# Reciprocal deviations of the layer norms by one GpSimd power instruction instead of eleven VectorE steps

### Which function is being tuned?

```python
def _layernorm(x, axis=-1, eps=1e-05):
    m = jnp.mean(x, axis=axis, keepdims=True)
    v = jnp.var(x, axis=axis, keepdims=True)
    return (x - m) / jnp.sqrt(v + eps)

x = x + attention(_layernorm(x), Wq, Wk, Wv, Wo)          # 16 heads of 8, window 64
x = x + experts(_layernorm(x), w_router, w1, w2, bias)    # top 2 of 8, capacity 2048 rows
```

### Which lines change?

The first three steps (`LN_SHORT` counts them and the mark of the statistics) stay on VectorE, in halves (2, 0) and (2, 1). The eleven others leave it: GpSimd raises the variances to the power of -0.5 in one `tensor_tensor`, behind its send in half (3, 0) (for the first sequence behind half (2, 1)), and VectorE waits for it in half (3, 1) (first: (3, 0)), where it does the closing operations that stood in (4, 0). The norms ahead of the loop and behind it keep all their steps.

```diff
+LN_SHORT = 4
+        minus_half = sb("minus_half", [P, 2 * TILES])
...
+            def deviations(b):
+
+                hi = 2 * TILES if 0 < b and b + 2 < BATCH else TILES
+                if b == 0:
+                    pool.wait_ge(c_half, 1)
+                    hi = 2 * TILES
+                pool.wait_ge(d_ln, LN_STEPS + LN_SHORT * (b + 1))
+                if b > 1:
+                    pool.wait_ge(s_xn2, 2 * (b - 1))
+                pool.tensor_tensor(out=rs_y[:, 0:hi], in0=veps[:, 0:hi], in1=minus_half[:, 0:hi],
+                                   op=ALU.pow).then_inc(p_rs, 1)
...
                     if not (first or second):
                         sends(b, t, half)
+                    if (t, half) == ((2, 1) if first else (3, 0)):
+                        deviations(b)
...
             late_constants()
+            pool.memset(minus_half[:, :], -0.5).then_inc(c_half, 1)
...
-                steps = {(2, 0): (1, 3), (2, 1): (3, 6), (3, 0): (6, 10), (3, 1): (10, 13), (4, 0): (13, LN_STEPS)}
+                steps = {(2, 0): (1, 3), (2, 1): (3, LN_SHORT)}
                 if first:
-                    steps = {(2, 0): (1, 4), (2, 1): (4, 9), (3, 0): (9, LN_STEPS)}
+                    steps = {(2, 0): (1, LN_SHORT)}
                 if (t, half) in steps:
-                    if (t, half) == (2, 1) and not first:
-                        dve.wait_ge(s_xn2, 2 * (b - 1))
                     norms(chain, 0, hi, range(*steps[t, half]))
-                    if steps[t, half][1] == LN_STEPS:
-                        if first:
-                            done = keep_norms(chain, 0, 1)
-                        if ahead:
-                            dve.wait_ge(s_xn, b * PAIRS + PAIRS)
-                            done = keep_norms(chain, TILES, b)
-                        if not first:
-                            chain.wait()
-                            done = nc.vector.scalar_tensor_tensor(out=ln2[:, :], in0=mean[:, 0:TILES], scalar=-1.0,
-                                                                  in1=rs_y[:, 0:TILES], op0=ALU.mult, op1=ALU.mult)
-                        done.then_inc(s_ln, 1)
+                if (t, half) == ((3, 0) if first else (3, 1)):
+                    dve.wait_ge(p_rs, b + 1)
+                    if first:
+                        done = keep_norms(chain, 0, 1)
+                    if ahead:
+                        dve.wait_ge(s_xn, b * PAIRS + PAIRS)
+                        done = keep_norms(chain, TILES, b)
+                    if not first:
+                        done = nc.vector.scalar_tensor_tensor(out=ln2[:, :], in0=mean[:, 0:TILES], scalar=-1.0,
+                                                              in1=rs_y[:, 0:TILES], op0=ALU.mult, op1=ALU.mult)
+                    done.then_inc(s_ln, 1)
```

More of the change, by code:

```diff
@@ L170, in moe_block_kernel @@
         d_init = sem("d_init")
+        c_half = sem("c_half")
+        p_rs = sem("p_rs")
         s_ln = sem("s_ln")
@@ L964, in sequence @@
             def sequence(b, old_route, first=False, last=False):
-                chain = Chain(d_ln, LN_STEPS * (b + 1))
+                chain = Chain(d_ln, LN_STEPS + LN_SHORT * b)
                 route = Chain(d_route, ROUTE_STEPS * (b - 1))
@@ L968, in sequence @@
                     slot(b, t, chain, route, old_route, first, last)
-                assert chain.steps == LN_STEPS + (b == BATCH - 1)
+                assert chain.steps == LN_SHORT + (b == BATCH - 1)
                 assert old_route is None or old_route.steps == ROUTE_STEPS
@@ L975, in _ @@
                 old_route = sequence(b, old_route, first=(b == 0), last=(b == BATCH - 1))
-            chain = Chain(d_ln, LN_STEPS * (BATCH + 1))
+            chain = Chain(d_ln, LN_STEPS + LN_SHORT * BATCH)
             route = Chain(d_route, ROUTE_STEPS * (BATCH - 1))
```

### What does the profiler show before the change?

How to read it: one execution, slowest core, us unless ns; L and a number is a source line. 1 busy time by engine, 2 the same in 40 slices (tenths; PEclk the granted TensorE clock), 3 DMA queues, 4 the chain that set the end, 5 groups by cost and what they waited for, 6 DMA issues and landing times. The chain is left out here.

```text
span 840.6 us, 18825 instructions
## 1 busy us (share of the span) xinstructions
PE 737.9 (88%) x7293; PEld 519.0 (62%) x7295; DVE 499.3 (59%) x1620; ACT 449.9 (54%) x923; POOL 356.4 (42%) x318
## 2 busy tenths in 40 slices
PE   6999999999999999999999996249998888989982
PEld 3555565565566566566566564216987778978872
DVE  7888888988888888878878878401213112212210
ACT  5576686686686586586686663103443333433430
POOL 3000000033233233233233254663877877877876
PEclk9999999999999999999999997559999999999996
DMA  4952000000010000000000011113455555555533
GB/s 134 383 186 63 9 15 8 11 30 25 28 31 25 29 31 25 28 30 25 28 32 26 27 47 35 50 41 120 61 87 100 71 86 92 77 85 80 68 33 32
DMA packets 49122, 50.27 MB, mean 60 GB/s; under 512 B 5905, under 2 KB 39336, under 8 KB 48016
## 3 DMA queue, kind: packets, MB, share of 16 engines
q0 software_dynamic: 22528, 17.22, 14.0%
q1 hardware_dynamic: 26512, 31.93, 11.7%
HBM read 17.70 MB, written 31.59 MB: 59 GB/s over the span
## 5 line engine op out<-in xcount | busy, mean ns | idle before, releaser
L434 POOL DMA_INDIRECT out<-y_sb,xg x128 | 198.6, 1552 | 68.3 <-issue 51.7
L355 POOL DMA_INDIRECT slots_dram<-rows_sb,slot_id x128 | 126.1, 985 | 218.0 <-PE sT_ps L1118 177.8
L677 DVE TRANSPOSE_TENSOR_REDUCE kmax<-sT_ps 128x32 f32<-128x1024 f32 x128 | 159.6, 1246 | 13.8 <-PE sT_ps L1101 13.6
L510 ACT ACTIVATE probsT<-sT_ps 128x1024 f32<-128x1024 f32 x128 | 132.4, 1035 | 60.9 <-PE sT_ps L1118 59.5
L609 ACT ACTIVATE hT<-sT_ps 128x512 f32<-128x512 f32 x128 | 76.6, 598 | 150.0 <-PE sT_ps L1329 138.8
L1101 PE MATMUL sT_ps<-qbd,kT 64*128 64x256 f32 x1024 | 132.5, 378 | 0.0
L1038 DVE TENSOR_TENSOR y_sb<-o_ps,xg 128x256 f32<-128x256 f32 x32 | 13.6, 425 | 183.5 <-DMA out<-y_sb,xg 100.3
L1329 PE MATMUL sT_ps<-xT_hl,w_hl 128*128 128x512 f32 x384 | 102.5, 418 | 22.5 <-DVE xT_hl L1028 16.1
L372 POOL TENSOR_TENSOR xbias<-x_sb,bias_sb 128x256 f32<-128x256 f32 x32 | 23.4, 731 | 192.9 <-PE sT_ps L1118 192.9
L1101 PEld LDWEIGHTS sT_ps<-qbd,kT 64*128 64x128 f32 x1024 | 98.0, 190 | 9.6
L1329 PEld LDWEIGHTS sT_ps<-xT_hl,w_hl 128*128 128x128 f32 x384 | 73.6, 198 | 40.7 <-DVE xT_hl L1028 16.7
(11 more groups left out here) (167 smaller groups left out, 1060.9 us busy)
## 6 DMA issues: line engine op xcount, KB each, us to landing
slots_dram<-empty_rows SPq DMA_DIRECT2D x8, 1096.0 KB, 16.4
xg<-slots_dram SPq DMA_DIRECT2D x32, 274.0 KB
out<-xbias SPq DMA_DIRECT2D x32, 128.0 KB
w_sb<-in_L_ffn_w SPq DMA_DIRECT2D x16, 256.0 KB
slots_dram<-rows_sb,slot_id POOLq DMA_INDIRECT x128
out<-y_sb,xg POOLq DMA_INDIRECT x128
out<-empty_rows SPq DMA_DIRECT2D x1, 1024.0 KB, 24.5
x_sb<-in_L_attn_x SPq DMA_DIRECT2D x1, 896.0 KB, 5.5
```

Of the source, the lines that this page charges most:

```text
L355: pool.indirect_dma_start(out=slots_dram, out_offset=bass.IndirectOffsetOnAxis(ap=slot_id[:, g % 2, k, j:j + 1].bitcast(U32), axis=0), in_ ...
L434: pool.indirect_dma_start(out=out, out_offset=bass.IndirectOffsetOnAxis(ap=xg[:, r, 4 * c + k, ROW - 1:ROW].bitcast(U32), axis=0), in_=y_s ...
L510: nc.scalar.activation(probsT[:, gp].rearrange("p b k h q -> p (b k h q)"), sT_ps[:, gp].rearrange("p b c -> p (b c)"), ACT.Exp).then_inc( ...
L677: nc.vector.tensor_reduce(kmax[:, u % 2, :], sT_ps[:, u % 2].rearrange("p b (c q) -> p (b c) q", q=32), AX.X, ALU.max, apply_transpose=Tru ...
```

### What were the times without the change?

| | |
|---|---|
| Median time | 835.31 us |
| Profiled execution, its own time and span | 842.32 us, 840.6 us |
| TensorE matmul busy, whole span | 737.9 us (88%) |
| VectorE busy, whole span | 499.3 us (59%) |
| ScalarE busy, whole span | 449.9 us (54%) |
| GpSimd busy, whole span | 356.4 us (42%) |
| 200 to 290 us: TensorE, VectorE, ScalarE, GpSimd busy | 85.43, 77.83, 60.70, 27.02 of 90 us |
| Granted TensorE clock, 200 to 290 us | 1.00 |

### What was predicted before the run?

The loop was taken to run at the pace of TensorE and VectorE in turn. Two half-slots 0.2 us shorter and two unchanged, 0.4 us in each of eight sequences, gave about 3 us: 832.5 us, range 828.5 to 851.

### Did it help?

Change in run time: -0.35%.

The kernel after takes 834.33 us against 836.57 us (medians of 20 runs each, measured together); the ratio of the two is 0.9965, 95% interval 0.995 to 0.998. Of 836.57 us that is 2.9 us less, with 1.7 and 4.2 us as the ends of the interval; the medians are 2.2 us apart.

A forecast was written before the change was run, and what follows sets the result against it.

The forecast's parts named there:

- A small gain: Whole kernel: likeliest a power that fits and about 3 us gained, 832.5 us; 5.6 us if 0.3 of removed work counted.
- 18 us of VectorE's busy time: Loop: eleven steps of about 0.2 us leave each sequence, some 2.3 us in four half-slots, eight times.
- The argument: Half-slot from 231.38 us: VectorE idles 0.39 us for TensorE at its end, so three steps less give little.
- 0.2 us each for two halves in eight sequences: Loop: two of four half-slots get 0.2 us shorter, the others nothing; 0.4 us a sequence, about 3 us in all.
- A power of 1 to 2 us: GpSimd, behind its send: the power on 16 elements per partition likeliest takes 1 to 2 us and fits; no row priced it.
- The addition that the guess leant on: GpSimd: an addition of 256 elements per partition takes 0.73 us, set beside the power's 16 elements.
- The 2.1 us of room: GpSimd, from its send's end to VectorE's need of the deviations: 2.9 us, or 2.1 us without the four steps between.
- The case of a power of 5 us: Strongest way to be slower: software power stalls VectorE and TensorE 2.5 us a sequence, 20 us less 3 us gained, 852 us.

### Why was the prediction right, and which of its terms were not?

A half, (3, 1) for example, is measured here from the start of one `part_max` to the start of the next.

**A small gain, 3 us forecast, 2.9 us measured (1.7 to 4.2).** The main cause: VectorE does eleven steps less in every sequence, and only those halves in which VectorE set the pace became shorter. Compared half by half with a second profile of the kernel before, these halves are 2.0 us shorter in sum, while the others repeat, save in single places. With the eleven steps kept and the power added beside them on GpSimd the ratio to the kernel before was 1.0006 (0.9987 to 1.0026), so the gain is that VectorE has less to do, and nothing that the power does. The other 0.9 us up to the measured middle is no larger than the measurement's uncertainty and was not traced. One run doesn't fit: with a multiplication in place of the power, which makes the deviations wrong, the halves were as short, yet the ratio was 1.000 (0.9986 to 1.0014). Why is open, so the lengths of the halves are shown, and that they are the whole of the measured gain is not.

**18 us of VectorE's busy time, of which about 3 us count.** 88 instructions with 16.0 us of duration in sum left VectorE; its busy time fell by less, 11.4 us (from 499.3 to 487.9 us), in part because one closing operation takes 0.69 us instead of 0.17 in four sequences. The argument was that a half-slot at whose end VectorE idles for TensorE gets no shorter when VectorE has less to do. That held. In the second profile of the kernel before VectorE shows no idle time in any of the halves that became 0.1 us shorter or more, and 0.24 to 0.48 us of it in half (3, 0) of sequences 1 to 7, which kept its length. Half (3, 1), with 0.39 us of idle time at its end in all sequences but one, stayed at 3.92 us, but for sequence 2. The idle time of half (3, 0) in sequence 3, before and after:

```profile
230.22 0.29 DVE L683 TENSOR_REDUCE negmax<-o_ps 128x32 f32<-128x128 f32 x1 [0.25 <-PE o_ps L1110]
```

```profile
229.28 0.29 DVE L702 TENSOR_REDUCE negmax<-o_ps 128x32 f32<-128x128 f32 x1 [0.96 <-PE o_ps L1127]
```

**0.2 us each for two halves in eight sequences: the sum fits, its terms less.** Half (2, 1) gave 0.11 to 0.15 us in sequences 2 to 7, half (4, 0) 0.17 to 0.30 us in sequences 1 to 4, 0.10 us in sequence 7 and nothing else. Half (4, 0) lost two steps and three closing operations, and which of them count was not measured. Sequence 0, where the steps were packed into fewer halves, gave 0.75 us by itself, and sequence 2 lost 0.51 us in half (3, 1), where the send ahead of the power came late and VectorE waited 0.64 us for the power; with the multiplication this half took 3.92 us again. The prediction took one sequence for all of them; the first and the third are different.

**"A power of 1 to 2 us" was wrong: it takes 2.94 us** for 16 elements per partition, and 1.70 us for 8. A multiplication in the same place takes 0.24 us. The addition that the guess leant on, 0.73 us for 256 elements, told nothing of it: the difference of 16 and 8 elements gives (2.94 - 1.70) / 8 = 0.155 us for each element of a power, against (0.73 - 0.24) / 240 = 0.002 us for each of an addition. The Trainium skill, GPSIMD Engine Reference, 3.1 Elementwise, has about 2.6 cycles an element for an addition; with its 1.2 GHz that is, as an estimate, 0.0022 us, and the trace agrees with its 0.002 us. That figure must not be carried to a power, by the two durations above.

**The 2.1 us of room were wrong too, and the two errors cancelled.** The room between the end of the send and VectorE's need was cut from 2.9 to 2.1 us because four steps before it would go. But they went from a half that TensorE paces, so VectorE did not arrive earlier: the send ended at 228.78 us, 2.9 us ahead of the need. VectorE ended `part_max` at 231.71 us, and the power ended at 231.74 us. It was luck: with the room as forecast, a power of 2.94 us would have held VectorE for 0.8 us in most sequences.

**The case of a power of 5 us, a stall of 2.5 us in each of eight sequences and 852 us, had the right total by the wrong terms.** (By its own room of 2.1 us the stall would be 2.9 us.) With a second power ahead of the first, 5.9 us in all, the kernel took 851.86 us (two runs). VectorE waited 2.93 us in sequence 3, but the sequence was 5.2 us longer: TensorE idled, its granted clock fell to 0.55 in the 7 us that followed, and eight matmuls took 1.91 instead of 1.03 us. Of the eight sequences four lost 3.9 to 5.2 us each, the first two 1.2 and 1.3 us, and the last two, with 8 elements, next to nothing. The Trainium skill, TensorE: Matmul & The Clock Gate, Part 1, has 1.2 GHz as the clock of an array that has been idle and 2.4 GHz as that of a busy one; the trace agrees, with 1.00 before the idle time and 0.55 behind it.

**What the first pair of profiles would have told wrongly.** By their spans the change saves 11.8 us. But 6.8 us of that lie behind the last `part_max` of the loop, in work that the change leaves alone: this part took 329.4 us before and 322.6 us after, and 325.5 us in the second profile of the kernel before. And in five sequences a half-slot whose work did not change was 0.2 to 0.5 us shorter. Taking out the wait that was removed from VectorE with the steps made that half short in the kernel before, which looked like proof; but it stayed short when the wait was put back into the kernel after, and it was short in a second profile of the unchanged kernel before. The long half belonged to the one execution.

### What carries over to other kernels?

Price a removal by the pace of each stretch: where an engine ends it waiting for another, less work for it gives only more idle time, and the result it hands on does not come earlier either. When dependent steps are replaced by one slow instruction elsewhere, compare its duration with the time until the result is wanted, and price the miss higher than the wait, since TensorE's clock can fall behind it. Compare stretches that repeat rather than spans of single executions, and profile the unchanged kernel a second time before explaining a difference in a stretch that the change does not touch.

### What was not expected of the hardware?

- GpSimd's power costs 0.155 us for each element per partition (1.70 us for 8, 2.94 us for 16).
- A small two-input instruction of VectorE that starts beside GpSimd's bias addition takes until that addition ends. In the kernel after, sequence 3, a multiplication of 8 elements with two inputs in SBUF took 0.70 us, from 231.78 to 232.48 us, beside an addition from 231.69 to 232.43 us; the next like it took 0.15 us. The Trainium skill, GPSIMD Engine Reference, 8. Key points, has GpSimd sharing its SBUF interfaces with VectorE, with contention where VectorE's instruction has two SBUF inputs; the trace agrees. The power did not hold up `part_max` or most of the small steps beside it, which took 0.15 to 0.21 us as elsewhere; once, in sequence 2 of the kernel with the power added, a step beside the last part of the power took 0.52 us.
- Single places differ from one execution to the next, with the same program or nearly: the half that begins slot 6 took 5.36 us as a rule, but 6.40 to 6.69 us in one or two sequences of four of the eight profiles. Its cause stays open.
